# Moving the second pass' input layer norm and seven weight splits of GpSimd from one stage to the next in a two-layer attention and experts kernel

**Trace summary.** How to read it: one execution, slowest core, us unless ns; L and a number is a source line. 1 busy time by engine, 2 the same in 40 slices (tenths; PEclk the granted TensorE clock), 3 DMA queues, 4 the chain that set the end, 5 groups by cost and what they waited for, 6 DMA issues and landing times.

```text
span 397.5 us, 8499 instructions; the slowest of 8 cores (394.8 to 397.5 us)
## 1 busy us (share of the span) xinstructions
PE 363.4 (91%) x3188; PEld 279.1 (70%) x3188; DVE 281.6 (71%) x860; ACT 210.0 (53%) x388; POOL 155.1 (39%) x181
## 2 busy tenths in 40 slices
PE   6979978989999889898899999999999999999984
PEld 2657757656787655577687777778767877787774
DVE  3566997435799812677678887787778877787754
ACT  3445325755531287343166567745675567656552
POOL 4401540001120000154556666655675576564340
PEclk9889989999999999999699999999999999999999
DMA  7996000000000000000000000000000000000000
GB/s 202 316 343 214 2 0 2 3 2 0 2 0 2 2 0 3 0 2 2 2 2 0 2 2 2 0 2 2 2 0 2 2 0 2 2 1 16 15 1 28
DMA packets 3769, 11.73 MB, mean 30 GB/s; under 512 B 272, under 2 KB 2576, under 8 KB 3472
## 3 DMA queue, kind: packets, MB, share of 16 engines
q1 hardware_dynamic: 3728, 11.18, 8.9%
HBM read 10.66 MB, written 0.52 MB: 28 GB/s over the span
## 4 chain that ended last, share of the span: by engine, by line
PE 29%; DVE 20%; issue 4%; ACT 4%; POOL 1%; POOLq 0%; DVEq 0%
DVE Pr L1473 7%; PE ps L782 6%; PE ps L565 5%; PE ps L855 4%; PE ps L809 4%; DVE st L1229 3%; PE ps L553 2%; PE ps L792 2%; DVE xh L1238 2%; ACT hT L1016 2%; DVE acc L1396 1%; DVE hf L1387 1%; DVE mv L1233 1%; PE ps L557 1%; PE ps L820 1%
## 5 line engine op out<-in xcount | busy, mean ns | idle before, releaser
L565 PEld LDWEIGHTS ps<-s_ffn,hf 128*128 128x128 f32 x544 | 69.1, 195 | 16.8 <-issue 10.7
L565 PE MATMUL ps<-s_ffn,hf 128*128 128x128 f32 x544 | 74.8, 282 | 5.5 <-DVE acc L1308 1.9
L1116 POOL TENSOR_TENSOR ln_v<-mv,s_start 128x2 f32<-128x2 f32 x40 | 7.9, 197 | 143.1 <-DVE mv L1233 142.3
L1162 POOL TENSOR_TENSOR rr<-rv,s_start 128x16 f32<-128x16 f32 x16 | 46.3, 2895 | 29.9 <-DVE rv L1488 29.9
L557 PE MATMUL ps<-xnT_high,up_high 128*128 128x512 f32 x88 | 45.2, 513 | 5.7 <-DVE acc L1308 3.2
L1473 DVE TENSOR_TENSOR Pr<-ps,s_attn 128x512 f32<-128x512 f32 x64 | 39.7, 683 | 14.6 <-PE ps L809 14.6
L923 ACT ACTIVATE hf<-ps 128x512 f32<-128x512 f32 x32 | 19.0, 596 | 45.1 <-PE ps L559 44.9
L1043 ACT ACT_TABLE_LOAD x32 | 41.1, 1283 | 1.3 <-PEq L1645 0.7
L559 PE MATMUL ps<-xnT_high,low_ffn 128*128 128x512 f32 x88 | 35.7, 406 | 0.0
L558 PE MATMUL ps<-xnT_low,up_high 128*128 128x512 f32 x88 | 35.5, 404 | 0.0
L782 PE MATMUL ps<-s_attn,hT 128*128 128x256 f32 x128 | 31.0, 385 | 0.0
(11 more groups left out here) (147 smaller groups left out, 771.1 us busy)
## 6 DMA issues: line engine op xcount, KB each, us to landing
s_attn<-w_attn SPq DMA_DIRECT2D x1, 3402.0 KB, 21.8
s_ffn<-w_ffn SPq DMA_DIRECT2D x1, 2944.0 KB, 30.1
s_ffn<-w_ffn SPq DMA_DIRECT2D x2, 768.0 KB, 10.5
s_attn<-w_attn SPq DMA_DIRECT2D x1, 580.5 KB, 6.4
x_in<-x SPq DMA_DIRECT2D x2, 256.0 KB, 10.2
s_ffn<-w_ffn SPq DMA_DIRECT2D x2, 256.0 KB, 4.7
out<-R SPq DMA_DIRECT2D x4, 128.0 KB, 1.8
xh<-w_fold SPq DMA_DIRECT2D x1, 320.0 KB, 12.2
```

The source lines that it names most:

```text
L565: last = mm(dst[:, i * P:(i + 1) * P], lhs[j][:, k * P:(k + 1) * P], rhs_blocks[j], start=(j == 0), stop=(j == n - 1))
L1162: G.tensor_tensor(rr[:, :], rv[:, :], W["minus_half"][:, :], ALU.pow).then_inc(var_root, 1)
```

**Timings so far.**

| what | value |
|---|---|
| median of 3 runs | 399.7 us (399.69 to 412.44) |
| profiled execution, its own time | 399.35 us |
| its span, slowest core (all cores 394.8 to 397.5) | 397.5 us |
| busy: TensorE / VectorE / ScalarE / GpSimd | 91% / 71% / 53% / 39% |
| first pass' rows on TensorE: first quad to the first quad of the columns | 36.70 to 65.83 us |
| last wait of VectorE over 0.1 us in the rows, and the next one | before 37.57 us, before 65.94 us |
| first pass' columns, period of a step on TensorE without other pieces (73.20 or 75.41 to the next) | 2.0 to 2.2 us |
| one exponential of the columns, two of them a step | 0.81 us |
| second pass' `turn0` on TensorE, and its two copies on ScalarE | 67.61 us; 68.25 to 69.33 us |
| second pass' `logits0` on TensorE; VectorE's choice behind it | 69.38 us; 70.48 to 72.45 us |
| VectorE's small maxima instructions (L1325, L1332, L1333) where GpSimd is idle | 0.17, 0.18, 0.19 us |

**Reference program.**

```python
    x = L0_attn_x                                  # (32, 256, 128), float32
    xn = _layernorm(x, axis=-1)
    x = x + _L0_attn_ref(xn, ...) + _L0_ffn_ref(xn, ...)     # 16 heads, ALiBi, causal softmax; 8 + 4 experts, top 2
    xn = _layernorm(x, axis=-1)
    x = x + _L1_attn_ref(xn, ...) + _L1_ffn_ref(xn, ...)     # 4 retention layers; 8 experts, top 2, and a shared one
    return x

def _L0_ffn_ref(x, gate_w, expert_bias, w1, w2):   # cut
    logits = jnp.einsum('btd,ed->bte', x, gate_w) + expert_bias
    topk_logits, topk_idx = jax.lax.top_k(logits, TOP_K)
    topk_w = jax.nn.softmax(topk_logits, axis=-1)
    ...
    h = jax.nn.silu(jnp.einsum('btd,efd->btef', x, w1))
    y = jnp.einsum('btef,edf->bted', h, w2)
    out = jnp.einsum('bte,bted->btd', w_ffn, y) + w_zero[..., None] * x
```

**Modification.** Seven pieces `("split1", i)` are new and take over GpSimd's part of the pieces `("round1", i)`; ScalarE still rounds at `round1`, in the rows. The splits are hung behind columns 0 to 5. `stats0` and `norm0` of the second pass go from rows 2 and 4 to columns 0 and 1, `turn0` and `logits0` from columns 0 and 1 to columns 2 and 3, `weights0` from columns 4 to columns 5. No instruction is added or taken away. The PSUM bank of `turn0` and `logits0` follows from the place in the list: from `pv` 0 on only bank 5 is left for them, and `turnmax` uses it too.

```diff
--- before.py
+++ after.py
@@ -192,10 +192,11 @@
 LAST_EXPERTS = experts1(0)
 SCORE = head(0) + experts0(0)[:2] + [("weights0", 0)]
 SCORE += first_block(0, experts0(0)[2:], 3, {
-    ("rows", 0): [("round1", 0)], ("rows", 1): [("round1", 1)], ("rows", 2): [("stats0", 1), ("round1", 2)], ("rows", 3): [("round1", 3)],
-    ("rows", 4): [("norm0", 1), ("round1", 4)], ("rows", 5): [("round1", 5)], ("rows", 6): [("round1", 6)],
-    ("cols", 0): [("turn0", 1)], ("cols", 1): [("logits0", 1)],
-    ("cols", 4): [("weights0", 1)], ("pv", 4): [("sums", 0, 0)], ("pv", 6): [("spread", 0, 0), ("fold",)], ("pv", 7): [("wo0", 0, 0), ("in1", 0)],
+    ("rows", 0): [("round1", 0)], ("rows", 1): [("round1", 1)], ("rows", 2): [("round1", 2)], ("rows", 3): [("round1", 3)],
+    ("rows", 4): [("round1", 4)], ("rows", 5): [("round1", 5)], ("rows", 6): [("round1", 6)],
+    ("cols", 0): [("stats0", 1), ("split1", 0), ("split1", 1)], ("cols", 1): [("norm0", 1), ("split1", 2), ("split1", 3)],
+    ("cols", 2): [("turn0", 1), ("split1", 4)], ("cols", 3): [("logits0", 1), ("split1", 5)],
+    ("cols", 5): [("weights0", 1), ("split1", 6)], ("pv", 4): [("sums", 0, 0)], ("pv", 6): [("spread", 0, 0), ("fold",)], ("pv", 7): [("wo0", 0, 0), ("in1", 0)],
 })
@@ -1153,7 +1154,7 @@
                     roots(n[0], in_stats, 2 * n[0] + 2, in_root)
                 elif kind == "turn1":
                     split_input(*n)
-                elif kind == "round1":
+                elif kind == "split1":
                     split_up1(*n)
```

**Outcome.** Run time went up by 0.83%.

The changed kernel took 402.9 us (median of 6 runs), the kernel before 399.7 us: slower, ratio 1.0083 with a 95% interval of 1.0063 to 1.0103. The profiled execution took 403.14 us, its slowest core (core 0) has a span of 401.3 us; the other cores have 396.2 to 401.2 us.

What follows compares the result with a forecast made beforehand. VectorE was taken to bound the rows, TensorE and ScalarE the columns. Rows gaining 4.7 us and columns costing 3.8 us gave net 0.9 us faster, likeliest 398.8 us, between 396.7 and 400.8 us.

Steps and rivals of the forecast that it cites:

- The mechanism in the rows: First pass' rows: VectorE sets the pace; statistics, normalisation and stretched small instructions leave its chain, together 5.4 us, 4.7 counted.
- its own work: Rows: TensorE's own work adds up to 23.4 of 29.1 us, so nearly all of the saving can be had.
- The waits in the columns: Columns: TensorE waits 3 us before the transpose, about 1 us before the gate's product, perhaps 0.3 at the reciprocal.
- ahead of the transpose: Columns: both instructions of the normalisation's second half may each wait for a split; transpose starts at 7.7 us, 3 us waiting.
- ahead of the gate's product: Columns: the product must wait in bank 5 until VectorE has shifted the queries, about 1 us.
- at the reciprocal: Columns: the weights come one step later, ahead of the reciprocal, perhaps 0.3 us.
- the sum of the columns: Columns: the waits, less some 0.5 us that TensorE takes back, cost 3.8 us.
- The 0.5 us that TensorE was to take back from other stalls: Columns: TensorE is already stalled by exponentials there and takes back some 0.5 us of the new waits.
- 1.90 us wait of TensorE in the rows: Rows of the kernel before: TensorE waits for VectorE once for 1.90 us, quoted to show VectorE sets the pace.
- The way to the slower side that was named: Columns: VectorE's choice waits for splits one by one, delaying tanh and exponentials, 2 us more, 400.8 us; no separate chance given.

**Why the prediction was wrong.**

The kernel was forecast 0.9 us faster, at 398.8 us; it became 3.2 us slower, 402.9 us. The main cause is TensorE's clock. In the columns (the transposed scores, their exponentials and the products with the values) TensorE waited 2.80 us for the second pass' normalised input, and 13.06 us at half clock, 1.2 GHz, followed, which cost 5.1 us on the slowest core. With nothing altered but 13 idle matmuls put into that wait, the transposes came as late behind the work ahead of them as before, the clock was whole behind them (half of the cores had a short spell of low clock later), and the kernel took 399.55 us: the ratio to the kernel before went from 1.0083 to 0.9996.

**The mechanism in the rows was right, its size 0.7 us low.** VectorE's chain set them; statistics, normalisation and small instructions stretched by GpSimd's splits were said to be 5.4 us of it, of which 4.7 were counted. The rows went from 29.13 to 23.70 us, 5.4 us, and in these 23.70 us TensorE is busy for 23.23: now its own work, forecast at 23.4 us, sets them. With the splits alone moved behind the columns, and nothing else, the rows took 26.03 us and the kernel 396.5 us, ratio 0.9937: over half of the gain on the slowest core is the collision of two engines, not work.

**The waits in the columns were nearly right.** The forecast had 3 us ahead of the transpose, about 1 us ahead of the gate's product and perhaps 0.3 us at the reciprocal; measured were 2.80, 0.87 and 0.67 us, the last one twice its size. The mechanism of the first was also the one forecast: the second half of the normalisation became ready as GpSimd started its seven splits in a row, and took 2.43 instead of 0.60 us. With the splits behind the columns it took 0.60 us and the wait was 0.94 us. The Trainium skill, in "SBUF — State Buffer", section "SBUF: two separate sides", says that a VectorE instruction with two SBUF inputs or in a two-port mode and one of GpSimd exclude each other for a whole instruction. The trace agrees on the times: in the kernel before, the last of three splits in a row ended at 51.22 us, and the small `TENSOR_SCALAR` that had begun at 50.06 ended at 51.26. In which mode an instruction ran it does not show.

**The step that failed is the sum of the columns, which took each wait at its own length and TensorE's speed behind it as given.** It had 3.8 us; measured were 9.6 us. Worked out from the runs: the later place of the head (the second pass' statistics, normalisation, transpose and gate) costs 2.6 us by itself (columns of 25.18 us with the splits out of the way, against 22.55 before), the collision with the splits makes the wait 1.86 us longer (2.80 - 0.94), and the low clock adds 5.1 us (21.33 us for the 180 matmuls from the transpose on, against 16.23 us at full clock with the idle matmuls, both with the splits running). These add up to 9.6 us. The clock, to which the forecast gave no term, is what turned a gain into a loss. Without it, it is an estimate from these numbers that the kernel would have gained about 0.9 us (5.4 - 4.5), the very figure that was forecast; that is luck in part, as the rows gave 0.7 us more than was counted and the columns took 0.7 us more. The 0.5 us that TensorE was to take back from other stalls was not seen: at full clock the columns grew by 4.5 us, and the three waits alone are 4.3.

**A sign was already in the kernel before.** The prediction quoted a 1.90 us wait of TensorE in the rows, and its row showed it: the eight matmuls behind that wait took 1.63 us, where the group before it took 1.05. The earlier group, then the view of that stretch, both from the kernel before:

```profile
47.53 1.05 PE L565 MATMUL ps<-s_ffn,hf 128*128 128x128 f32 x8
```

```profile
50.00:52.10 2.10, 0.26 (x2) 0.00 (x0) 2.03 (x6) 1.11 (x2) 1.84 (x3) 1.00 0.00 0
52.15:55.90 3.75, 3.75 (x23) 3.02 (x24) 3.72 (x9) 0.00 (x0) 0.60 (x1) 0.56 0.00 0
```

There the granted clock was 0.56 for 3.75 us, but VectorE was busy for 3.72 us of that stretch and TensorE's slowness was nearly hidden behind it. All eight cores waited 1.87 to 1.90 us there; five then had a spell of low clock, and the other three kept a clock of 1.00. With the 26.03 us that the rows take without splits, and what the stretched instructions add on each core, the low clock comes to 0.2 to 0.3 us on the five and to nothing on the three, an estimate from their rows. In the columns TensorE itself sets the pace, and nothing hides it. The Trainium skill, in "TensorE: Matmul & The Clock Gate", section "HAM oscillation — how this bites in real kernels", describes a kernel whose clock falls again in each wait for a DMA between bursts of matmuls. The trace agrees in that the clock fell with a wait, to 0.50 for 13.06 us; here the wait was for another engine.

**The way to the slower side that was named did not happen.** VectorE's choice of the two experts was to wait for the splits instruction by instruction. In the changed kernel it began at 77.20 us, after the last split (75.79 us). With the idle matmuls in the wait its first part did run beside the splits (67.40 to 76.48 us on GpSimd), and only one of its instructions was stretched, a `TENSOR_TENSOR` in SBUF. VectorE's timeline there:

```profile
75.07 0.17 DVE L1248 MAX8 m<-lg 128x8 f32<-128x12 f32 x1
...
75.58 0.16 DVE L1252 FIND_INDEX8 i<-m,lg 128x8 uint32<-128x12 f32 x1
...
76.08 0.42 DVE L1253 TENSOR_TENSOR gd<-m 128x4 f32<-128x4 f32 x1
```

The first two take 0.17 and 0.16 to 0.17 us without a split as well. The third took 0.42 us instead of 0.15 and ended at 76.50 us, with the last split.

**What stays open.** Why the low clock lasted 13 us on core 0 and 3 to 4 us on core 5, under the same program and nearly the same wait, is not settled; in both TensorE shows as busy. Nor is it settled why the 1.9 us wait in the rows was followed by a low clock on five cores and not on three. The short later spells that half of the cores still had with the idle matmuls, one core with the splits behind the columns and one with the head moved alone, are not explained either; the stretch from the transpose on took 17.3 to 17.5 us on them against 16.2 us elsewhere.

**What to carry to other kernels.**

Where work is moved into a stage in which TensorE sets the pace, price a new wait of TensorE twice: its own length, and the matmuls behind it at half clock; here 2.8 us of wait brought up to 5.1 us more, while waits of 0.8 to 1.0 us mostly brought nothing. Read the durations of the matmuls behind the longest waits in the trace at hand before summing. Moving one engine's long instructions out of another's critical chain was worth some 2.5 us by itself, but only if their new place is held there by something: GpSimd's splits had no wait of their own, so being put "behind columns 0 to 5" made them one block that started as soon as the roots were done, exactly beside the normalisation that needed them out of the way.

**What the runs showed of the hardware.**

- The collision of VectorE and GpSimd goes by the kind of VectorE's instruction. Beside splits of 1.24 to 1.30 us each, the two-input instructions with only SBUF operands (0.17 became 1.04 us, 0.19 became 1.28 us) and `TENSOR_SCALAR` (0.18 became 1.20 us) ended where a split ended; `MAX8` and `FIND_INDEX8` (0.16 to 0.17 us), a sum with one operand in PSUM (0.69 us) and the reductions out of PSUM (1.82 us for two) were not stretched.
- A gap of 2.63 to 2.80 us was followed by half clock on all eight cores, for lengths so different that the same 180 matmuls took 17.7 to 21.3 us, against 16.2 at full clock. A gap of 1.87 to 1.90 us in the kernel before was followed by a spell of low clock on five of eight cores.
- Thirteen matmuls of zeros, 2.97 us in all, kept the clock at 1.00 through that gap (66.60 to 70.02 us on the slowest core) and for the transposes behind it, which took 0.66 us on all eight cores.
